# A four-layer graph network on eight cores: spread packs by 64-row tiles, the GAT left term and the allowed mask on VectorE, new orders

## The chip, the cores and the metric

The program runs on all 8 cores of one Trainium2 chip. Each core takes 2 of the 16 graphs and works alone; nothing is exchanged. The metric is device time in microseconds of the slowest core. One execution was also taken with the hardware profiler, and the trace of its slowest core (core 6) is read below. Engines: PE is TensorE, DVE is VectorE, ACT is ScalarE, POOL is GpSimd, SP is SyncE.

## The reference

Each graph has 512 nodes with 128 features and an integer relation matrix `adj`. Four layers follow each other, each with a residual and a layer norm:

```python
x = ln(x + transformer(x, adj))   # 8 heads of 16, softmax over allowed, FFN 128-512-128
x = ln(x + gat(x, adj))           # e = leaky(el[:,None] + er[None,:]); softmax where adj > 0
x = ln(x + relational(x, adj))    # sum over 4 relations of (adj == r) @ x @ W_r
x = ln(x + two_convs(x, adj))     # mean over adj == 1, root weight, ELU, twice
# allowed = (adj > 0) | (adj.T > 0) | eye
# el = (x @ W) @ a_left ; er = (x @ W) @ a_right
```

## The kernel before

The 512 nodes of a graph are 4 tiles of 128 rows. Every engine runs a list of pieces written out by hand (`PE_PROGRAM`, `ACT_PROGRAM`, `DVE_PROGRAM`, `POOL_PROGRAM`, `SP_PROGRAM`); a piece `attn.S.3@0` is role, name, number and graph. The two graphs are interleaved: while graph 0 is in attention, graph 1 is projected. Engines run their lists strictly in order and wait on semaphores.

Attention of a graph, in pieces:

- `next.proj.0/1/2` project x to q, k and v (one PSUM bank each, `A`). `x_turned` holds the transposed x of one graph at a time: graph 1's load is issued by SP after `next.proj.2@0`, and PE waits for it ahead of `next.proj.0@1`.
- `next.spread`: q and k of 8 heads stand in 4 pairs of 32 rows. A matmul with the selection matrix `spread` lays each pair out on 128 partitions (two heads of 64 rows, high and low parts), and ACT copies the bank into `q_pack` or `k_pack`. There are 8 packs a graph, each of two matmuls (high, low) on a tile of 32 rows of the array (L608).
- `attn.S.n`: two score matmuls on 64-row tiles (L621), whose row maxima DVE takes (L1107, `S.0` to `S.31`). `attn.M`: the maxima are turned (L628). `attn.T.n`: scores again, turned, with the maxima taken off (L644, L648); ACT takes exp (L910, `T.0` to `T.31`).
- The mask: for key tiles 1, 3, 5, 7 PE adds `barred` (L654); for tiles 0, 2, 4, 6 POOL multiplies the probabilities by `allowed` (L1368, four of 512 columns for each `attn.mask`). `allowed` is made from `barred` once a graph, on POOL (L1362).
- `attn.V.n`: probabilities times values, into `C_bank` (L669). `V.0` waits for the masks of tile 0.

Then `mid` (output projection, FFN, GAT) and `late` (relations, the two convolutions). `attn` of graph 1 runs beside `mid` of graph 0. In the GAT, PE computes er for all nodes (`gat_right`, L736) and el by matmuls with one column (L734); ACT copies el out (L940); DVE adds er and the mask and takes the maximum (`gat_max`, L1184), waiting for el.

POOL's list is in this order: `attn.allowed.0@0 next.adj.0@1 attn.mask.0@0`, then the masks, `mid.x.0@0`, `attn.allowed.0@1`, `attn.mask.0@1`. `next.adj.0@1` is the load of graph 1's adjacency (1 MB).

Of the kernel before, what the change touches and what calls it, by code (L numbers as in the profile page):

```python
# [68 lines left out]
def order(text):  # L69
# [21 lines left out]
    mid.turn_back.0@1 mid.wo.0@1 mid.turn_back.1@1 mid.wo.1@1 late.agg.0@0 mid.turn_z.0@1 late.agg.1@0 mid.ff1.0@1
    mid.ff1.1@1 late.aggb.0@0 late.aggb.1@0 mid.turn_z.1@1 mid.ff2.0@1 mid.ff2.1@1 late.agg.2@0 mid.ff1.2@1
    mid.ff1.3@1 late.agg.3@0 mid.ff2.2@1 mid.ff2.3@1 late.aggb.2@0 late.aggb.3@0 late.rel.0@0 late.rel.1@0
    late.rel.2@0 late.rel.3@0 mid.turn_y1.0@1 mid.turn_y1.1@1 mid.gat_right.0@1 mid.gat_right.1@1 late.turn_y3.1@0
    late.turn_y3.0@0 late.near1.0@0 late.near1b.0@0 late.near1b.1@0 late.root.0@0 late.near1.1@0 mid.gat_h.0@1
# [5 lines left out]
    late.rel.1@1 late.aggb.3@1 late.rel.2@1 late.rel.3@1 late.turn_y3.0@1 late.turn_y3.1@1 late.near1.0@1
    late.near1b.0@1 late.near1.1@1 late.root.0@1 late.near1b.1@1 late.near_w.0@1 late.near_w.1@1 late.turn_h1.0@1
    late.near2.0@1 late.near2b.0@1 late.turn_h1.1@1 late.near2b.1@1 late.near2.1@1 late.near2b.2@1 late.near2.2@1
    late.near2b.3@1 late.near2.3@1 late.near2.4@1 late.near2.5@1 late.root.1@1 late.near2b.4@1 late.near2b.5@1
    late.near_w.2@1 late.near_w.3@1
""")
ACT_PROGRAM = order("""
    next.proj.2@0 next.proj.0@1 next.proj.1@1 attn.M.0@0 next.spread.0@1 next.spread.1@1 attn.T.0@0 next.spread.2@1
    attn.T.1@0 next.spread.3@1 attn.T.2@0 attn.T.3@0 next.spread.4@1 next.spread.5@1 attn.T.4@0 attn.T.5@0
    next.spread.6@1 attn.T.6@0 attn.T.7@0 next.spread.7@1 attn.T.8@0 attn.T.9@0 attn.T.10@0 attn.T.11@0 attn.T.12@0  # L110
    attn.T.13@0 attn.T.14@0 attn.M.1@0 attn.T.15@0 attn.T.16@0 attn.T.17@0 attn.T.18@0 attn.T.19@0 attn.T.20@0
    attn.T.21@0 next.proj.2@1 attn.T.22@0 attn.C.0@0 attn.T.23@0 attn.T.24@0 attn.T.25@0 prep.fold.0@0 attn.T.26@0
    attn.T.27@0 attn.T.28@0 attn.T.29@0 attn.T.30@0 attn.M.0@1 attn.T.31@0 attn.T.0@1 attn.T.1@1 attn.C.1@0 attn.T.2@1
    attn.T.3@1 attn.T.4@1 attn.T.5@1 mid.back.0@0 attn.T.6@1 mid.back.1@0 attn.T.7@1 attn.T.8@1 mid.rstd.0@0
    attn.T.9@1 attn.T.10@1 mid.z.0@0 mid.rstd.1@0 attn.T.11@1 attn.T.12@1 attn.T.13@1 mid.ff1.0@0 mid.z.1@0
    mid.ff1.1@0 mid.ff1.2@0 attn.T.14@1 attn.M.1@1 attn.T.15@1 mid.ff1.3@0 attn.T.16@1 mid.rstd.2@0 attn.T.17@1
    attn.T.18@1 attn.T.19@1 mid.rstd.3@0 attn.T.20@1 attn.T.21@1 attn.T.22@1 attn.T.23@1 mid.rstd.4@0 attn.T.24@1
    attn.T.25@1 mid.rstd.5@0 mid.y1.0@0 attn.T.26@1 attn.T.27@1 mid.y1.1@0 attn.C.0@1 mid.el.0@0 mid.el.1@0
    attn.T.28@1 attn.T.29@1 mid.score.0@0 mid.score.1@0 mid.score.2@0 attn.T.30@1 mid.score.3@0 mid.h.1@0
    mid.gat_exp.0@0 mid.h.0@0 attn.T.31@1 mid.gat_exp.1@0 mid.gat_turn.0@0 mid.gat_exp.2@0 mid.gat_turn.1@0  # L120
    mid.gat_exp.3@0 mid.gat_turn.2@0 attn.C.1@1 mid.gat_turn.3@0 mid.rstd.6@0 mid.back.0@1 mid.high.0@0 mid.back.1@1
    mid.rstd.7@0 mid.rstd.0@1 mid.z.0@1 mid.high.1@0 mid.rstd.1@1 mid.ff1.0@1 mid.ff1.1@1 late.agg.0@0 late.agg.1@0
    mid.z.1@1 late.degree.0@0 mid.ff1.2@1 mid.ff1.3@1 mid.rstd.2@1 late.degree.0@1 mid.rstd.3@1 late.agg.2@0
    late.agg.3@0 mid.rstd.4@1 mid.rstd.5@1 mid.y1.0@1 mid.y1.1@1 late.rstd.0@0 mid.el.0@1 mid.el.1@1 late.rstd.1@0
    late.high.0@0 mid.score.0@1 late.high.1@0 late.y3.0@0 mid.score.1@1 mid.score.2@1 mid.score.3@1 late.near.0@0
    mid.h.0@1 mid.gat_exp.0@1 mid.h.1@1 mid.gat_exp.1@1 late.near.1@0 mid.gat_turn.0@1 mid.gat_turn.1@1
# [1331 lines left out]
```

## Time and profile before

| what | us |
|---|---|
| median of 3 runs | 207.04 (205.32 to 209.23) |
| the profiled execution | 204.92 |
| its span on the slowest core (6) | 203.1 |
| spans of the eight cores | 197.3 to 203.1 |
| PE busy on core 6 | 177.3 (87% of the span) |
| DVE, ACT, POOL busy | 142.1, 116.0, 70.0 |

The span runs from the first to the last instruction of a core; the execution holds 1.8 us more around it. Matmuls are pipelined and their ends modelled, so that a busy PE is not PE at its peak.

### The profile page before, as it was taken

Reading aid. Unit: us, or ns where it says so; the run is one execution under the profiler, and the core shown is the slowest. Engines: PE = TensorE matmul, PEld = TensorE weight load, DVE = VectorE, ACT = ScalarE, POOL = GpSimd, SP = SyncE. Lnnn points to the kernel's source line nnn. Section 1 sums busy time; section 2 is a strip of 40 time slices with the busy share of each in tenths; the row PEclk is TensorE's granted clock in tenths of the full one; section 3 lists DMA queues with packets and bytes.
Section 4 is the critical chain, followed back from the end, with each engine's and each line's share of the span. In section 5 each row is a group of like instructions: output and inputs, shape, how many; then the busy total and the mean of one; then the engine's idle time right before and its main releaser. Section 6 shows DMA issues by size and latency. Waiting matters only on the chain.

```text
span 203.1 us, 3127 instructions; the slowest of 8 cores (197.3 to 203.1 us)
## 1 busy us (share of the span) xinstructions
PE 177.3 (87%) x1020; PEld 107.0 (53%) x1028; DVE 142.1 (70%) x443; ACT 116.0 (57%) x273; POOL 70.0 (34%) x75
## 2 busy tenths in 40 slices
PE   7975899999999999499989899799969899996760
PEld 2332435456425345157724458477847797675550
DVE  4479962354998786835595677887888577575864
ACT  2371136443757646366658895589656984445631
POOL 4820474404481789969446100170000002000000
PEclk9999555555999999889999999999996999999997
DMA  5475828200000000000000000000000000000001
GB/s 134 65 115 143 269 105 153 56 0 0 0 5 0 2 2 0 3 0 0 0 3 0 2 0 5 0 0 0 3 0 2 0 3 0 0 27 28 0 0 53
DMA packets 2464, 5.99 MB, mean 29 GB/s; under 512 B 400, under 2 KB 912, under 8 KB 2192
## 3 DMA queue, kind: packets, MB, share of 16 engines
q0 software_dynamic: 720, 2.10, 6.2%
q1 hardware_dynamic: 1584, 3.43, 5.6%
q10 hardware_dynamic: 144, 0.26, 0.3%
q8 instruction: 8, 0.13, 0.3%
q14 instruction: 8, 0.07, 0.1%
HBM read 7.36 MB, written 0.52 MB: 39 GB/s over the span
## 4 chain that ended last, share of the span: by engine, by line
PE 68%; DVE 10%; DMA 7%; POOL 5%; issue 5%; ACT 4%; DVEq 0%; POOLq 0%; ACTq 0%
PE C_bank L669 7%; PE A_pair L608 4%; PE ring L621 3%; PE ring L789 3%; PE ring L644 3%; DMA codes<-adj 3%; PE A_pair L711 3%; POOL allowed L1362 3%; PE A_pair L720 3%; DMA wts<-weights 2%; POOL probs L1368 2%; PE B_bank L621 2%; PE B_bank L644 2%; PE ring L648 2%; PE C_bank L797 2%
## 5 line engine op out<-in xcount | busy, mean ns | idle before, releaser
L1368 POOL TENSOR_TENSOR probs<-probs,allowed 128x512 f32<-128x512 f32 x32 | 36.3, 1161 | 29.6 <-ACT probs L910 29.5
L1107 DVE CUSTOM_DVE_ANT_0 ring<-ring,barred 128x512 f32<-128x512 f32 x39 | 27.0, 713 | 12.0 <-PE ring L621 11.5
L910 ACT ACTIVATE probs<-ring 128x512 f32<-128x512 f32 x39 | 22.2, 594 | 12.7 <-PE ring L648 5.2
L1107 DVE CUSTOM_DVE_ANT_0 B_bank<-B_bank,barred 128x512 f32<-128x512 f32 x25 | 17.3, 717 | 9.8 <-PE ring L621 5.6
L910 ACT ACTIVATE probs<-B_bank 128x512 f32<-128x512 f32 x25 | 14.3, 595 | 12.4 <-PE B_bank L648 6.8
L1393 POOL TENSOR_TENSOR skip<-state,rows 128x512 f32<-128x512 f32 x2 | 2.5, 1268 | 53.2 <-DVE state L1134 53.2
L669 PE MATMUL C_bank<-probs,values 128*32 128x512 f32 x128 | 17.7, 632 | 2.9 <-POOL probs L1368 2.9
L1134 DVE TENSOR_SCALAR state<-state,moments,rstd 128x128 f32<-128x128 f32 x40 | 15.0, 419 | 3.3 <-ACT rstd L1013 3.1
L621 PE MATMUL ring<-k_pack,q_pack 64*128 64x512 f32 x39 | 15.0, 579 | 2.1 <-DVE maxima L1107 1.4
L1362 POOL TENSOR_SCALAR allowed<-barred 128x2048 bf16<-128x2048 bf16 x2 | 10.7, 5362 | 11.5 <-DVE barred L1072 11.4
L644 PE MATMUL ring<-q_pack,k_pack 64*128 64x512 f32 x39 | 13.6, 523 | 0.6 <-ACT probs L910 0.6
L1010 ACT ACTIVATE log_var<-moments,eps_tile 128x2 f32<-128x2 f32 x24 | 7.1, 295 | 10.1 <-DVE moments L1123 9.8
L621 PEld LDWEIGHTS ring<-k_pack,q_pack 64*128 64x128 f32 x39 | 5.8, 225 | 11.7 <-DVE maxima L1107 6.9
L1118 DVE BATCH_NORM_STATS2 stats<-state 128x6 f32<-128x128 f32 x48 | 11.4, 279 | 0.4
L648 PE MATMUL ring<-shift,hot 64*128 64x512 f32 x39 | 11.3, 433 | 0.0
L644 PEld LDWEIGHTS ring<-q_pack,k_pack 64*128 64x128 f32 x39 | 5.5, 204 | 10.6 <-issue 4.9
L621 PE MATMUL B_bank<-k_pack,q_pack 64*128 64x512 f32 x25 | 10.5, 529 | 0.2 <-DVE maxima L1107 0.2
L644 PE MATMUL B_bank<-q_pack,k_pack 64*128 64x512 f32 x25 | 9.8, 554 | 0.1
L1107 DVE DVE_READ_ACCUMULATOR2_ANT maxima<- 128x1 f32 x64 | 9.0, 141 | 0.0
L648 PE MATMUL B_bank<-shift,hot 64*128 64x512 f32 x25 | 8.3, 469 | 0.0
L1123 DVE BATCH_NORM_AGGREGATE moments<-stats 128x2 f32<-128x6 f32 x48 | 5.9, 163 | 2.2 <-issue 0.2
L621 PEld LDWEIGHTS B_bank<-k_pack,q_pack 64*128 64x128 f32 x25 | 4.4, 219 | 4.7 <-issue 2.9
(278 smaller groups left out, 443.5 us busy)
## 6 DMA issues: line engine op xcount, KB each, us to landing
wts<-weights SPq DMA_DIRECT2D x1, 1216.0 KB, 9.9
codes<-adj POOLq DMA_DIRECT2D x4, 256.0 KB, 6.9
codes<-adj POOLq DMA_DIRECT2D x1, 1024.0 KB, 10.4
rows<-vec_rows SPq DMA_DIRECT2D x1, 576.0 KB, 5.8
x_b<-x SPq DMA_DIRECT2D x2, 256.0 KB, 10.8
out<-state SPq DMA_DIRECT2D x4, 128.0 KB, 1.7
wts<-weights SPq DMA_DIRECT2D x1, 272.0 KB, 4.7
x_turned<-xT ACTq DMA_DIRECT2D x1, 256.0 KB, 4.9
```

Of the source, the lines that this page charges most:

```text
L608: last = nc.tensor.matmul(spread_bank(g, n), spread[rows_in_pair, ("q", "k").index(which), low, :], parts[low][rows_in_pair, :], start=(lo ...
L621: nc.tensor.matmul(bank_of(g, "S", i), pair_of(q_packs, g, h)[:, t * P:(t + 1) * P], pair_of(k_packs, g, h), start=True, stop=True, tile_p ...
L644: nc.tensor.matmul(bank, pair_of(k_packs, g, h)[:, kt * P:(kt + 1) * P], pair_of(q_packs, g, h), start=True, stop=False, tile_position=pla ...
L648: last = nc.tensor.matmul(bank, hot[at, half, :], shift[g][grp][at, :], start=False, stop=on_pool, tile_position=place_of(h))
L669: last = nc.tensor.matmul(C_bank[j * SLOT:(j + 1) * SLOT, :], values[g][:, kt, grp * GROUP + j, :], probs[n % 4][:, j, :], start=(kt == 0) ...
L910: nc.scalar.activation(probs[slot % 4][:, j, :], bank_of(g, "T", n), ACT.Exp, scale=SCALE).then_inc(exped, 1)
L1010: nc.scalar.activation(third(log_var[g][:, ts(h)]), moments[g][:, ts(h), 1:2], ACT.Ln, bias=eps_tile[:, :]).then_inc(log_ready[role], 1)
L1107: nc.vector.tensor_tensor_reduce(out=bank, in0=bank, in1=barred[g][:, t, :], scale=1.0, scalar=-3e38, op0=ALU.add, op1=ALU.max, accum_out= ...
L1118: last = nc.vector.bn_stats(stats[g][:, t, :], state[g][:, t, :])
L1134: last = nc.vector.tensor_scalar(rows_t, rows_t, moments[g][:, t, 0:1], rstd[g][:, t:t + 1], ALU.subtract, ALU.mult)
L1362: nc.gpsimd.tensor_scalar(allowed[:, :, :], barred[g][:, :, :], NEVER / 2, None, ALU.is_ge).then_inc(allowed_ready, 1)
L1368: nc.gpsimd.tensor_tensor(probs[n % 4][:, j, :], probs[n % 4][:, j, :], allowed[:, n % TILES, :], ALU.mult).then_inc(masked, 1)
```

## The change

Five things are edited.

- Graph 1's packs are spread in 4 pieces in place of 8 (`spread_two_pairs`). Two copies of the selection matrix, `wide_spread`, are laid out by POOL at the start, so that pairs 0 and 2 (or 1 and 3) of q or k are each selected by a matmul on a tile of 64 rows, the one on rows 0 to 63 and the other on rows 64 to 127, into the two banks of `A`. ACT copies both. Graph 0's packs are spread as before.
- `allowed` is made on DVE (`next.allowed`), after `attn.S.17` of each graph, and no longer on POOL.
- el is computed on DVE: a product of each row of the state with `left_row` and its sum (`mid.el`, 4 instructions a graph). PE's one-column matmuls and ACT's copies of el go. `gat_max` no longer waits for el, but `gat_top` and ACT's copy of h do. The fold of the weights computes the row by a matmul of 128 columns.
- POOL clears and fills `wide_spread` at its start: 2 memsets and 4 copies more, and one broadcast of `a_l`.
- All orders are written anew. POOL: `next.adj.0@1` comes first and `mid.x.0@0` ahead of `mask.6@0`, `mid.x.0@1` ahead of `mask.0@1`. PE: `next.proj.0@1` comes after `attn.S.6@0` (after `S.4` before), `V.0@0` and `V.1@0` ahead of `M.1@0`. DVE: `late.is_one.0@1` comes right ahead of `late.resid.0@1`. The load of x, one transfer a graph, stands in SP's list as before.

```diff
 PE_PROGRAM = order("""
-    attn.S.7@0 next.spread.0@1 next.proj.1@1 attn.S.8@0 attn.M.0@0 attn.S.9@0 next.spread.1@1 attn.T.0@0
+    attn.S.7@0 next.proj.1@1 attn.S.8@0 attn.M.0@0 next.spread.0@1 attn.T.0@0 attn.T.1@0 attn.S.9@0 attn.S.10@0
...
 POOL_PROGRAM = order("""
-    attn.allowed.0@0 next.adj.0@1 attn.mask.0@0 attn.mask.2@0 attn.mask.4@0 attn.mask.6@0 mid.x.0@0 attn.allowed.0@1
+    next.adj.0@1 attn.mask.0@0 attn.mask.2@0 attn.mask.4@0 mid.x.0@0 attn.mask.6@0 mid.x.0@1 attn.mask.0@1 mid.x1.0@0
...
+        wide_spread = [k_packs[1][:, 2 * odd + 1, :].rearrange("p (w l c) -> p w l c", w=2, l=2) for odd in range(2)]
+        left_row = x_turned[:, 0:P]
...
+            def spread_two_pairs(n):
+
+                odd, k = divmod(n, 2)
+                if n == 0:
+                    pe.wait_ge(wide_ready, 4)
+                    pe.wait_ge(qk_lo, 4)
+                else:
+                    pe.wait_ge(pack_in, 2 * PAIRS + 2 * n)
+                for low in range(2):
+                    for far in range(2):
+                        at = slice(far * ROWS_A_HEAD, (far + 1) * ROWS_A_HEAD)
+                        last = nc.tensor.matmul(A[far], wide_spread[odd][at, k, low, :], ((q_hi, q_lo), (k_hi, k_lo))[k][low][at, :],
+                                                start=(low == 0), stop=(low == 1), tile_position=(far * ROWS_A_HEAD, 0))
+                        if low == 1:
+                            last.then_inc(spread_done, 1)
...
-                    for i, t in enumerate(tiles_of(h)):
-                        nc.tensor.matmul(A[h][:, i:i + 1], turned[g][:, t * P:(t + 1) * P], gat_left[:, :],
-                                         start=True, stop=True)
...
+                if what == "spread" and g:
+
+                    odd, k = divmod(n, 2)
+                    for far in range(2):
+                        act.wait_ge(spread_done, 2 * PAIRS + 2 * n + (far + 1))
+                        nc.scalar.activation((q_packs, k_packs)[k][g][:, 2 * far + odd, :], A[far], ACT.Copy).then_inc(pack_in, 1)
...
+                if what == "allowed":
+                    if g:
+                        dve.wait_ge(masked, len(MASKED[0]) * GROUP)
+                    all_barred(dve, g)
+                    nc.vector.tensor_scalar(allowed[:, :, :], barred[g][:, :, :], NEVER / 2, None,
+                                            ALU.is_ge).then_inc(allowed_ready, 1)
...
+                if what == "el":
+                    if g == 0 and n == 0:
+                        dve.wait_ge(gat_w_ready, 1)
+                    alone(dve, normed["mid"][n], g * 4 + 3)
+                    for t in tiles_of(n):
+                        last = nc.vector.tensor_tensor_reduce(
+                            out=h_nat[g][:, t, :], in0=state[g][:, t, :], in1=left_row, scale=1.0, scalar=0.0, op0=ALU.mult,
+                            op1=ALU.add, accum_out=el[g][:, t:t + 1])
+                    last.then_inc(el_in[n], 1)
```

On PE, from the turn of graph 0's first maxima (`M.0@0`) to its second pair of `T`, this stood before (L608 is a spread matmul on 32 rows, L644 and L648 are `T`, L621 is `S`):

```order
L628 MATMUL B_bank<-wts,maxima 66x128 x4
L621 MATMUL B_bank<-k_pack,q_pack 128x512
L621 MATMUL ring<-k_pack,q_pack 128x512
L608 MATMUL A_pair<-k_hi,spread 128x512
L608 MATMUL A_pair<-k_lo,spread 128x512
L644 MATMUL ring<-q_pack,k_pack 128x512 x2
L648 MATMUL ring<-shift_0,hot 128x512 x2
L608 MATMUL A_pair<-q_hi,spread 128x512
L608 MATMUL A_pair<-q_lo,spread 128x512
```

And this stands there now (L605 is a spread matmul on 64 rows, read from `k_pack`, where `wide_spread` lies; L660 and L664 are `T`, L637 is `S`):

```order
L644 MATMUL B_bank<-wts,maxima 66x128 x4
L605 MATMUL A_pair<-q_hi,k_pack 128x512 x2
L605 MATMUL A_pair<-q_lo,k_pack 128x512 x2
L660 MATMUL B_bank<-q_pack,k_pack 128x512
L660 MATMUL ring<-q_pack,k_pack 128x512
L664 MATMUL B_bank<-shift_0,hot 128x512
L664 MATMUL ring<-shift_0,hot 128x512
L660 MATMUL ring<-q_pack,k_pack 128x512 x2
L664 MATMUL ring<-shift_0,hot 128x512 x2
L637 MATMUL B_bank<-k_pack,q_pack 128x512 x2
```

The two matmuls of each part now stand together for two tiles, and the spread moved ahead of the first `T`.

On POOL, around the second `allowed`, this stood before (`skip` and `x_b` are the pieces `mid.x`, L1368 the masks):

```order
L1368 TENSOR_TENSOR probs<-probs,allowed 128x512 [waits exped] x3
L1375 TENSOR_TENSOR ff_bias<-rows 128x128 [waits rows_ready,x_loaded0]
L1377 TENSOR_TENSOR skip<-x_b_0,rows 128x512 [waits ff_bias_ready]
L1380 TENSOR_TENSOR x_b_0<-x_b_0,rows 128x512 [waits x_bo_ready]
L1362 TENSOR_SCALAR allowed<-barred 128x2048 [waits allow,masked]
L1368 TENSOR_TENSOR probs<-probs,allowed 128x512 [waits exped,allowed_ready]
```

And this stands there now:

```order
L1411 TENSOR_TENSOR ff_bias<-rows 128x128 [waits rows_ready,x_loaded0]
L1413 TENSOR_TENSOR skip<-x_b_0,rows 128x512 [waits ff_bias_ready]
L1416 TENSOR_TENSOR x_b_0<-x_b_0,rows 128x512 [waits x_bo_ready]
L1404 TENSOR_TENSOR probs<-probs,allowed 128x512 [waits exped,allowed_ready]
L1404 TENSOR_TENSOR probs<-probs,allowed 128x512 [waits exped] x3
L1413 TENSOR_TENSOR skip<-x_b_1,rows 128x512 [waits x_loaded1]
L1416 TENSOR_TENSOR x_b_1<-x_b_1,rows 128x512 [waits x_bo_ready]
L1404 TENSOR_TENSOR probs<-probs,allowed 128x512 [waits exped,allowed_ready]
```

The mask of tile 6 of graph 0 moved behind graph 0's `mid.x`, and graph 1's `mid.x` ahead of the first mask of graph 1.

## Rows read from the trace of the kernel before

**Rows 1.** The page: TensorE's granted clock, in tenths, in 40 slices of 5.1 us.

```profile
PEclk9999555555999999889999999999996999999997
```

**Rows 2.** Busy time by stage on core 6; behind POOL the granted clock, DMA share, GB/s.

```profile
20.00:26.70 6.70, 5.99 (x11) 2.07 (x10) 5.89 (x18) 0.69 (x1) 3.75 (x1) 0.50 0.90 287
26.70:50.30 23.60, 23.27 (x70) 12.74 (x71) 10.79 (x30) 11.28 (x21) 9.10 (x8) 0.50 0.26 48
...
53.70:69.70 16.00, 15.60 (x103) 6.43 (x105) 13.86 (x39) 9.99 (x22) 9.04 (x8) 1.00 0.01 2
69.70:84.90 15.20, 12.16 (x81) 5.83 (x81) 12.27 (x35) 8.59 (x18) 13.03 (x9) 1.00 0.00 1
84.90:88.10 3.20, 3.19 (x13) 0.89 (x14) 1.01 (x5) 0.07 (x1) 3.04 (x3) 0.50 0.02 5
```

**Rows 3.** Cores 0 and 6, 13 to 54 us: busy time and granted clock.

```profile
core 0: us, PE busy (x) PEld busy (x) DVE busy (x) ACT busy (x) POOL busy (x), PEclk, DMA share, GB/s
13.00:54.00 41.00, 37.64 (x153) 17.50 (x154) 30.48 (x89) 18.84 (x35) 19.91 (x14) 0.75 0.35 90
...
core 6: us, PE busy (x) PEld busy (x) DVE busy (x) ACT busy (x) POOL busy (x), PEclk, DMA share, GB/s
13.00:54.00 41.00, 37.20 (x115) 18.36 (x120) 26.90 (x77) 16.81 (x31) 15.12 (x10) 0.63 0.37 93
```

**Rows 4.** Cores 0 and 6: span and mean granted clock.

```profile
core 0: 197.3 us, clock 0.925
...
core 6: 203.1 us, clock 0.902
```

**Rows 5.** The chain that ended last, 29 to 34 us: start, duration, what.

```profile
29.22 1.15 PE A_pair L608 x2
30.36 0.72 PE ring L644
31.08 0.43 PE ring L648 x2
31.51 2.00 PE A_pair L608 x4
```

**Rows 6.** POOL in order of time; the bracket is the idle time before.

```profile
28.38 0.63 POOL L1318 DMA_DIRECT2D codes<-adj  x1
...
74.82 5.36 POOL L1362 TENSOR_SCALAR allowed<-barred 128x2048 bf16<-128x2048 bf16 x1
80.27 4.49 POOL L1368 TENSOR_TENSOR probs<-probs,allowed 128x512 f32<-128x512 f32 x4
84.72 1.27 POOL L1377 TENSOR_TENSOR skip<-x_b,rows 128x512 f32<-128x512 f32 x1
```

**Rows 7.** PE in order of time, 84 us and the GAT of graph 0.

```profile
84.91 1.94 PE L669 MATMUL C_bank<-probs,values 128*32 128x512 f32 x8 [2.88 <-POOL probs L1368]
...
110.89 0.51 PE L734 MATMUL A_pair<-gat_left,turned 128*128 128x1 f32 x4
111.26 0.68 PE L736 MATMUL A_pair<-turned,gat_right 128*128 128x256 f32 x2
```

**Rows 8.** DVE in order of time.

```profile
82.69 2.15 DVE L1134 TENSOR_SCALAR state<-state,moments,rstd 128x128 f32<-128x128 f32 x2
...
89.73 0.60 DVE L1134 TENSOR_SCALAR state<-state,moments,rstd 128x128 f32<-128x128 f32 x2
...
113.20 0.69 DVE L1184 CUSTOM_DVE_ANT_0 big_b<-A_pair,barred 128x512 f32<-128x512 f32 x1 [2.63 <-ACT el L940]
...
118.38 0.68 DVE L1059 TENSOR_SCALAR barred<-codes 128x2048 bf16<-128x2048 bf16 x1
```

**Rows 9.** The load of graph 1's turned x and its first projection, in order of time.

```profile
15.74 0.33 SPq L534 DMA_DIRECT2D x_turned<-xT  x1
...
19.21 1.34 PE L582 MATMUL A_pair<-x_turned,wts 128*128 128x512 f32 x2 [1.90 <-DMA x_turned<-xT]
```

**Rows 10.** The page: DMA issues, KB each, us from issue to landing.

```profile
codes<-adj POOLq DMA_DIRECT2D x1, 1024.0 KB, 10.4
```

More of the change, by code:

```diff
@@ L91 @@
[L91 to L95, printed above, removed]
@@ L101 @@
[L101 to L105, printed above, removed]
+    attn.S.0@0 attn.S.1@0 attn.S.2@0 attn.S.3@0 next.proj.2@0 attn.S.4@0 attn.S.5@0 attn.S.6@0 next.proj.0@1
@@ L110 @@
[L110 to L114, printed above, removed]
@@ new lines @@
+    mid.moments.1@0 attn.S.26@1 attn.S.27@1 mid.apply.1@0 attn.S.28@1 attn.no_edge.0@0 attn.S.29@1 attn.S.30@1
+    attn.S.31@1 mid.resid.2@0 mid.stats.2@0 mid.moments.2@0 mid.apply.2@0 mid.resid.3@0 mid.stats.3@0 mid.moments.3@0
+    mid.resid.4@0 mid.stats.4@0 mid.apply.3@0 mid.moments.4@0 mid.resid.5@0 mid.stats.5@0 mid.apply.4@0
+    mid.moments.5@0 mid.apply.5@0 mid.el.0@0 mid.gat_max.0@0 mid.gat_max.1@0 mid.gat_max.2@0 mid.gat_max.3@0
+    mid.leaky.0@0 mid.el.1@0 mid.gat_top.0@0 mid.gat_top.1@0 mid.leaky.1@0 mid.leaky.2@0 late.is_one.0@0
@@ new lines @@
+    mid.leaky.3@1 mid.gat_inv.0@1 late.elu.1@0 late.rest.0@0 mid.gat_inv.1@1 mid.resid.6@1 mid.stats.6@1 late.rest.1@0
+    mid.moments.6@1 late.part3.0@0 mid.apply.6@1 mid.resid.7@1 late.part3.1@0 mid.low.0@1 mid.stats.7@1 late.root.1@0
+    mid.moments.7@1 mid.apply.7@1 mid.low.1@1 late.pre.2@0 late.pre.3@0 late.elu.2@0 late.resid.2@0 late.elu.3@0
+    late.degree.0@1 late.resid.3@0 late.stats.3@0 late.stats.2@0 late.moments.3@0 late.moments.2@0 late.apply.2@0
+    late.apply.3@0 late.is_one.0@1 late.resid.0@1 late.stats.0@1 late.resid.1@1 late.moments.0@1 late.stats.1@1
@@ L607, in spread_heads @@
                 for low in range(2):
[L608 removed]
+                    last = nc.tensor.matmul(spread_bank(n), spread[rows_in_pair, ("q", "k").index(which), low, :],
                                             parts[low][rows_in_pair, :], start=(low == 0), stop=(low == 1),
@@ L1347, in _ @@
                                         ALU.add).then_inc(hot_ready, 1)
+            for odd in range(2):
+                nc.gpsimd.memset(wide_spread[odd].bitcast(F32), 0.0).then_inc(wide_zeroed, 1)
+            pool.wait_ge(wide_zeroed, 2)
+            pool.wait_ge(spread_ready, 4)
+            for pair in range(PAIRS):
+                at = slice(pair * SLOT, (pair + 1) * SLOT)
+                nc.gpsimd.tensor_copy(wide_spread[pair % 2][at, :, :, :], spread[at, :, :, :]).then_inc(wide_ready, 1)
+            pool.wait_ge(wide_ready, PAIRS)
             for g in range(GRAPHS):
```

201 lines of the change are left out of this document (98 added, 103 removed).

## Prediction

> **What bounds the kernel now.** I read the views in this order. The slices of the granted clock come first, as PE is the busiest engine: from about 20 to 50 us the clock stands at 5 tenths, that is at the 1.2 GHz level, and nearly everywhere else at 2.4 GHz [rows 1]. The table by stage says what PE does there: from 26.7 to 50.3 us it is busy 23.27 of 23.60 us, at 0.50 [rows 2]. So this stretch is bound by PE at half clock, while DVE (10.79) and ACT (11.28) idle for half of it. From 53.7 to 69.7 PE is again nearly gapless (15.60 of 16.00), at 1.00, with DVE close behind it (13.86) [rows 2]. From 69.7 to 84.9 PE has 3.0 us of gaps, and POOL is the fullest engine (13.03 of 15.20); 3.2 us at 0.50 follow at once [rows 2]. Rows of POOL and PE name the cause: `allowed` of graph 1 holds POOL for 5.36 us from 74.82, the four masks of tile 0 run from 80.27 to 84.76, and `V.0@1` starts at 84.91 after 2.88 us in which PE waited for them [rows 6, 7].
>
> That the half clock sets the span is seen between cores that run the same program. Over 13 to 54 us core 0 has a mean clock of 0.75 and core 6 of 0.63 [rows 3]; with two levels this is 20.5 and 30.3 us at half clock (twice 0.25 and 0.37 of 41). Their spans are 197.3 and 203.1 us [rows 4]: 5.8 us for 9.8 us, some 0.6 us for each us at half clock. I take 0.5, which is what PE loses.
>
> **The change part by part.** The sum is made against core 6, 203.1 us, with 1.8 us around it.
>
> Packs. Before, two first packs take 1.15 us each and three times four matmuls take 2.00 [rows 5] (one first pack at 23.6 and two fours at 35.1 and 39.9 repeat the rows shown): 8.3 us, all in the chain, all at half clock. A piece now has the shape of a `T`: two matmuls on 64 rows for the two halves of the array, then two more. Such a `T` took 0.72 + 0.43 = 1.15 us at the same clock [rows 5]. Four pieces are 4.6 us, so **-3.7**. Ends: 0, if the halves do not overlap, and -3.7. ACT copies eight banks as before; `T.0` and `T.1` stand behind the first piece on PE and cover its two copies, other `S` and `T` the rest. `wide_spread` costs POOL six instructions at its start, ahead of the first score: nothing.
>
> The clock. With the packs shorter, PE reaches the end of this stage sooner, but at half clock until the clock comes back. Before, on core 6 it came back at 50.3, 8.6 us behind the last pack; on core 0 the whole half-clock time was 9.8 us shorter [rows 3]. I take the end of the half clock as 5 us earlier than the shorter packs alone would put it, **-2.5**, with ends of 0 (nothing but the packs) and -5.5 (11 us earlier, just beyond core 0's shortening). Here a rule can be weighed. PE was busy for 23.27 of 23.60 us and the clock stayed at 0.50 [rows 2]. The Trainium skill, page "TensorE: Matmul & The Clock Gate", section "What's actually happening", says that the throttled state is the default and that activity of the PE releases it. By that rule the clock would return as soon as PE runs without gaps; the trace does not agree for busy time as the profile counts it.
>
> First stage, 13 to 27 us. PE now has two more pairs of scores ahead of graph 1's first projection, whose wait for the turned x was 1.90 us [rows 9]; but the load is also issued a pair later, and DVE's maxima pace the stage either way. I take 0, with ends of -1.9 and +0.7 (the new `allowed` on DVE, below).
>
> `allowed`. On DVE an operation of this shape and type, 128x2048 bf16, takes 0.68 us [rows 8] against 5.36 on POOL [rows 6]. On POOL graph 1's masks no longer wait for it. POOL's line from the last mask of graph 0 is then `mid.x.0@1` (two of 1.27 [rows 6]) and the masks (4.49), and `mid.x.0@0` has moved ahead of `mask.6@0`, some 3 us. POOL is thereby 5.4 us shorter in the stage, and the wait of 2.88 goes: **-2.9**, ends 0 and -2.9. What is late next in front of `V.0@1` is PE's own line. The 3.2 us at half clock came right behind that gap, so without it **-1.6**, ends 0 and -1.6.
>
> What it costs: `allowed@1` waits on DVE until all 16 masks of graph 0 are done, as it overwrites the tile they read. Queued behind it on DVE are `S.18@1` and the rest, and PE waits for these to free banks. `mask.6@0` now comes up to 3 us later, behind `mid.x.0@0`, against a DVE that gets to this point at about the same time as before. DVE also waits for POOL's work: a pair of 128x128 operations took 2.15 us while the masks ran and 0.60 without [rows 8]. I take **+1.0**, ends 0.7 (the operation itself) and +3.7 (the full 3 us and it).
>
> el. For graph 0 PE loses two sets of one-column matmuls, 0.37 us each (110.89 to 111.26 [rows 7]), and DVE, which waited 2.63 us for ACT's el [rows 8], starts `gat_max` at the end of `gat_right` instead, some 0.4 us sooner: **-1.1**. For graph 1 DVE itself is late, as two el of the second half stand ahead of `gat_max`; I take 0. An el is a quarter of the columns of a `gat_max` of 0.69 us [rows 8], so between 0.17 and 0.69 each; I take 0.3, as a fixed part is likely. Ends for both graphs together: +2.4 (four of 0.69 on the path, less the 0.4) and -2.2 (the same gain in both).
>
> Orders. `late.is_one.0@1` now stands ahead of `late.resid.0@1` on DVE, where the chain runs: **+0.7** by the 0.68 us of an operation of that shape [rows 8], ends 0 and 0.7. Other moves I take at nothing, between -1.5 and +1.5, the size of the smaller waits shown.
>
> The sum: -3.7 - 2.5 - 2.9 - 1.6 + 1.0 - 1.1 + 0.7 = -10.1. That is a span of 193.0 and an execution of 194.8, which I give as 195. The median of the runs stands 2.1 us above this execution; I add nothing for it and leave it to the range.
>
> **The rivals.** (A) The clock returns soon. For it: core 0 shows the half clock can be 9.8 us shorter with the old packs already [rows 3]; the packs of 32 rows, in which it stayed low, are gone. Against: no stretch of core 6's 23.6 us shows it. If the half clock ends 8 us sooner than I take, 4 us more go: 191. The rule on the clock gate above would give this one.
>
> (B) The change doesn't do what it says: the two 64-row tiles of a piece run one after the other, a piece costs 2.00 us as four matmuls did, and with it the clock's gain goes: 195 + 3.7 + 2.5 = 201. Against: `T` pairs of the same tiles do overlap [rows 5].
>
> (C) Slower: a collision of transfers. Graph 1's adjacency was issued at 28.38, behind `allowed` [rows 6]; now POOL issues it some 11 us sooner, when eight scores are done, at about the time at which SP issues the turned x. It took 10.4 us by itself [rows 10], and DMA already moves 287 GB/s from 20 to 26.7 [rows 2]. PE's projection waits for the turned x in order, with all scores behind it. SP's own loads keep DMA at that rate until about 26.7 and it falls to 48 GB/s behind them [rows 2]; the 1 MB of the adjacency adds 3.7 us at 287 GB/s. If x landed last of all that, at about 31 in place of 19.2 [rows 9], PE, which got there at 17.3 and has two score pairs more ahead of it now, so about 21, would wait 10 us and lose the clock's 2.5 too: 207.5. It decides from a landing at about 31 on. Against: the x came in 3.5 us with other loads queued behind it [rows 9]. The Trainium skill, page "DMA: Bandwidth & Descriptors", section "Issuing engines are not separate DMA queues", says that DMAs of different engines run on the same 16 DMA engines and interleave; by it x would come later but not last, and the sum would hold with a wait of a microsecond or two. No row here shows both together.
>
> **How the numbers follow.** My forecast, 193 to 198, has 0.50; A, 187 to 193, 0.25; B or its like (a new wait that takes half of the gain), 198 to 203, 0.14; C, 203 and over, 0.11. The range leaves out 0.1 at each side: 188 to 203. About 2% is what a measurement of this kernel can tell from no change, here 202.9 and 211.2. Faster by over 2%: 0.50 + 0.25 + 0.14 less a little, 0.86; slower, the far part of C, 0.04; the same, 0.10.
>
> **What would show it.** In the changed profile: four spread pieces of 1.1 to 1.2 us at half clock, or about 0.6 at full; a half-clock stretch in the slices that ends by 45 us on the slowest core; no wait of PE for masks in front of `V.0@1`, and no half clock behind it; `allowed` at about 0.7 us on DVE; `gat_max` right behind `gat_right`. I am wrong if the half clock is as long as before, if PE waits at graph 1's first projection for many microseconds, or if DVE stands at `allowed@1` for over 3 us.

## The result, and the profile after

The changed kernel takes 194.97 us (median of 4 runs, 194.42 to 195.78) against 207.62 us (median of 4 runs, one more than before the prediction, 205.32 to 209.23) for the kernel before: a ratio of 0.948, 95% interval 0.944 to 0.952. Ratios and intervals leave out slow executions (one die's cores over 1% longer than the other's at a lower clock, or over 1.5% above the fastest), among them five of the six of run 4 below, four of the six of run 5 and the profiled ones of run 2, run 5 and the kernel before; medians and ranges hold all. Its profiled execution took 194.94 us with a span of 193.1 us on the slowest core, now core 7, against 204.92 and 203.1 on core 6. The total came out as forecast (195), but not by the steps of the forecast: one of them missed by 6.9 us, and the others together by as much the other way, which is luck.

The granted clock in 40 slices, now of 4.8 us (answers to [rows 1]):

```profile
PEclk9996555999999999999999999999975999999996
```

The long stretch at 5 tenths is three slices in place of six and ends by 34 us; a short dip at about 145 us and the one at the end have counterparts before. By stretch, core 7, with the columns of [rows 2]: the wait for the turned x, then from the first turn of maxima of graph 0 to that of graph 1, from there to `V.0@1`, and from there to the second turn of graph 1:

```profile
19.00:28.68 9.68, 2.58 (x7) 1.21 (x7) 4.75 (x17) 0.60 (x1) 0.00 (x0) 0.50 0.91 182
34.34:67.05 32.71, 31.61 (x190) 15.23 (x191) 27.12 (x76) 22.74 (x45) 20.22 (x19) 1.00 0.02 6
67.05:77.69 10.64, 10.64 (x78) 5.29 (x76) 8.87 (x24) 6.95 (x14) 8.26 (x7) 1.00 0.00 1
77.69:88.64 10.95, 10.88 (x67) 7.30 (x66) 8.67 (x28) 8.18 (x20) 6.88 (x8) 1.00 0.01 1
```

PE stands idle for most of the first row and is nearly gapless at full clock in the other three. PE in order of time, core 7: graph 1's first projection, the first turn of maxima, the first spread piece, and `V.0@1` (answers to [rows 5, 7, 9]):

```profile
28.68 2.08 PE L582 MATMUL A_pair<-x_turned,wts 128*128 128x512 f32 x2 [6.94 <-DMA x_turned<-xT]
34.34 0.63 PE L644 MATMUL B_bank<-wts,maxima 128*66 128x128 f32 x4 [0.49 <-DVE maxima L1130]
35.14 0.50 PE L605 MATMUL A_pair<-q_hi,k_pack 64*128 64x512 f32 x2 [0.17 <-DVE k_lo L1114]
35.44 0.43 PE L605 MATMUL A_pair<-q_lo,k_pack 64*128 64x512 f32 x2
...
77.69 1.06 PE L685 MATMUL C_bank<-probs,values 128*32 128x512 f32 x8
```

The wait for x is 6.94 us where it was 1.90 [rows 9]; the spread piece takes 0.73 us, at full clock; and `V.0@1` has no wait in front of it where it had 2.88 [rows 7]. The issues of the two loads of graph 1 and POOL's masks, core 7 (answers to [rows 6, 9]):

```profile
19.00 0.33 SPq L534 DMA_DIRECT2D x_turned<-xT  x1
...
17.27 0.58 POOL L1351 DMA_DIRECT2D codes<-adj  x1 [0.69 <-PE ring L637]
...
63.38 4.51 POOL L1404 TENSOR_TENSOR probs<-probs,allowed 128x512 f32<-128x512 f32 x4
...
72.64 3.40 POOL L1404 TENSOR_TENSOR probs<-probs,allowed 128x512 f32<-128x512 f32 x3 [0.23 <-ACT probs L929]
```

The adjacency is issued 1.73 us ahead of the turned x; the masks of tile 0 of graph 1 end at 76.04, 1.65 us before `V.0@1`. The time from issue to landing, core 7 (answers to [rows 10]; x took 3.4 us on core 6 before):

```profile
codes<-adj POOLq DMA_DIRECT2D x1, 1024.0 KB, 10.6
...
x_turned<-xT SPq DMA_DIRECT2D x1, 256.0 KB, 9.6
```

DVE, core 7: `allowed` of graph 1, the first el, the first `gat_max` (answers to [rows 8]), and what stands behind `is_one.0@1` in the late part:

```profile
68.05 1.62 DVE L1108 TENSOR_SCALAR allowed<-barred 128x2048 bf16<-128x2048 bf16 x1
...
99.20 0.28 DVE L1216 CUSTOM_DVE_ANT_0 h_nat<-state,x_turned 128x128 f32<-128x128 f32 x1
...
101.72 0.69 DVE L1207 CUSTOM_DVE_ANT_0 big_b<-A_pair,barred 128x512 f32<-128x512 f32 x1 [2.01 <-issue]
...
171.89 0.42 DVE L1268 TENSOR_TENSOR state<-C_bank,skip 128x256 f32<-128x256 f32 x1 [0.46 <-PE C_bank L810]
```

`allowed` starts 0.16 us after the last mask of graph 0 ended (67.89), with no idle time of DVE before it, `gat_max` follows `gat_right.1@0` (which ends at 101.54), and behind `is_one.0@1` (which ends at 171.43) DVE still waits for PE.

Put together by stretch, slowest core before (6) against slowest core after (7), from the starts of the same PE pieces in the two traces:

| stretch | before | after | difference |
|---|---|---|---|
| start to first turn of maxima, `M.0@0` | 27.4 | 34.3 | +6.9 |
| to `M.0@1` (the middle stretch, with the packs) | 42.1 | 32.7 | -9.4 |
| to `V.0@1` | 15.4 | 10.6 | -4.8 |
| to graph 0's first GAT sum | 35.9 | 33.3 | -2.6 |
| to the end | 82.3 | 82.1 | -0.2 |

So the questions are why x came late, what it cost, and why the middle stretch lost 9.4 us where the sum had 6.2 for packs and clock together.

### The profile page after: what moved, and what is told of

It is laid out like the page before. It is cut to its first block, busy times and chain, and to the rows that moved or that the text cites. A ratio compares the mean times of both kernels' runs of the same rounds, so it can differ in the third digit from the quotient of the medians.

```text
span 193.1 us, 3133 instructions; the slowest of 8 cores (187.7 to 193.1 us)
## 1 busy us (share of the span) xinstructions
PE 165.7 (86%) x1012; PEld 101.3 (52%) x1012; DVE 142.6 (74%) x461; ACT 114.2 (59%) x269; POOL 65.4 (34%) x80
## 4 chain that ended last, share of the span: by engine, by line
PE 61%; DVE 16%; DMA 11%; issue 5%; ACT 5%; DVEq 0%; POOLq 0%; ACTq 0%
PE C_bank L685 7%; DMA x_turned<-xT 5%; PE A_pair L736 4%; DMA codes<-adj 3%; DVE state L1157 3%; DMA wts<-weights 3%; PE ring L802 3%; PE ring L637 3%; PE ring L660 3%; PE B_bank L660 2%; DVE stats L1141 2%; PE B_bank L559 2%; PE A_pair L727 2%; PE C_bank L810 2%; PE B_bank L810 2%
## 5 line engine op out<-in xcount | busy, mean ns | idle before, releaser
L1130 DVE CUSTOM_DVE_ANT_0 ring<-ring,barred 128x512 f32<-128x512 f32 x44 | 29.8, 715 | 2.3 <-PE B_bank L637 0.9
L929 ACT ACTIVATE probs<-ring 128x512 f32<-128x512 f32 x36 | 20.4, 603 | 9.6 <-PE ring L670 5.0
L929 ACT ACTIVATE probs<-B_bank 128x512 f32<-128x512 f32 x28 | 16.0, 596 | 3.0 <-PE B_bank L670 2.3
L1130 DVE CUSTOM_DVE_ANT_0 B_bank<-B_bank,barred 128x512 f32<-128x512 f32 x20 | 13.8, 708 | 4.7 <-PE B_bank L637 2.6
L637 PE MATMUL ring<-k_pack,q_pack 64*128 64x512 f32 x44 | 15.2, 502 | 2.2 <-DVE maxima L1130 1.4
L685 PE MATMUL C_bank<-probs,values 128*32 128x512 f32 x128 | 16.2, 601 | 0.0
L1157 DVE TENSOR_SCALAR state<-state,moments,rstd 128x128 f32<-128x128 f32 x40 | 13.6, 385 | 2.5 <-ACT rstd L1030 2.1
L660 PE MATMUL ring<-q_pack,k_pack 64*128 64x512 f32 x36 | 12.2, 454 | 0.5 <-ACT probs L929 0.2
L637 PEld LDWEIGHTS ring<-k_pack,q_pack 64*128 64x128 f32 x44 | 6.2, 196 | 10.7 <-issue 4.9
L1422 POOL TENSOR_TENSOR skip<-state,rows 128x256 f32<-128x256 f32 x4 | 4.0, 1008 | 21.5 <-DVE state L1157 21.5
L660 PE MATMUL B_bank<-q_pack,k_pack 64*128 64x512 f32 x28 | 10.9, 459 | 0.0
L664 PE MATMUL ring<-shift,hot 64*128 64x512 f32 x36 | 10.6, 391 | 0.0
L582 PE MATMUL A_pair<-x_turned,wts 128*128 128x512 f32 x4 | 3.2, 886 | 7.3 <-DMA x_turned<-xT 7.3
L664 PE MATMUL B_bank<-shift,hot 64*128 64x512 f32 x28 | 9.4, 403 | 0.0
L637 PE MATMUL B_bank<-k_pack,q_pack 64*128 64x512 f32 x20 | 8.3, 522 | 0.4 <-ACT probs L929 0.4
L1114 DVE SCALAR_TENSOR_TENSOR q_lo<-A_pair,cols,q_hi 128x512 fp32r<-128x512 f32 x2 | 1.5, 751 | 9.2 <-ACT q_hi L906 9.2
## 6 DMA issues: line engine op xcount, KB each, us to landing
codes<-adj POOLq DMA_DIRECT2D x1, 1024.0 KB, 10.6
```

Source lines behind the costliest of these rows:

```text
L637: nc.tensor.matmul(bank_of(g, "S", i), pair_of(q_packs, g, h)[:, t * P:(t + 1) * P], pair_of(k_packs, g, h), start=True, stop=True, tile_p ...
L660: nc.tensor.matmul(bank, pair_of(k_packs, g, h)[:, kt * P:(kt + 1) * P], pair_of(q_packs, g, h), start=True, stop=False, tile_position=pla ...
L664: last = nc.tensor.matmul(bank, hot[at, half, :], shift[g][grp][at, :], start=False, stop=on_pool, tile_position=place_of(h))
L685: last = nc.tensor.matmul(C_bank[j * SLOT:(j + 1) * SLOT, :], values[g][:, kt, grp * GROUP + j, :], probs[n % 4][:, j, :], start=(kt == 0) ...
L929: nc.scalar.activation(probs[slot % 4][:, j, :], bank_of(g, "T", n), ACT.Exp, scale=SCALE).then_inc(exped, 1)
L1130: nc.vector.tensor_tensor_reduce(out=bank, in0=bank, in1=barred[g][:, t, :], scale=1.0, scalar=-3e38, op0=ALU.add, op1=ALU.max, accum_out= ...
```

## Experiments

The **middle stretch** below is always from the first to the third turn of maxima on PE (`M.0@0` to `M.0@1`), which holds nearly the same work in all kernels (with the new orders a pair of scores, `S.8@1`, and the first spread piece are inside it that stood outside before). Each kernel was timed beside the kernel before on the same chip. The latter's median lay between 206.06 and 207.62 us, so differences between medians of two runs are sure to 1 or 2 us only.

**1. Adjacency behind the turned x** (the changed kernel).

```diff
                     pool.wait_ge(scored, 8)
+                    pool.wait_ge(xT_loaded, 32)
                     nc.gpsimd.dma_start(both_codes[g][:, :, :, :].rearrange("p t w n -> p (t w n)"),
```

> The changed kernel, but POOL issues graph 1's adjacency only once graph 1's turned x has landed. Theory 1 (the two loads collide, and the wait costs what it is long): x lands some 3.5 us after its issue, PE waits 0 to 2 us at graph 1's first projection instead of 4.5 to 7.4, the half clock ends as much earlier, and the time is some 5 us lower, about 190. Theory 2 (the wait pays for the clock): x comes as early, but PE's clock stays at half until about 45 us as it did in the kernel before, the spread pieces take 1.1 us each, and the time is 193 to 197. Theory 3 (x is late for another reason, the loads queued behind it on SP): PE waits 5 us or more as now and the time stays at 195.

Measured: 190.0 us (189.79 to 190.59), ratio 0.921 (0.916 to 0.925). x took 2.6 to 4.0 us, PE waited 0.0 to 1.6 us, and the middle stretch was 32.6 to 33.5 us on the eight cores, as in the changed kernel (32.6 to 33.5). The half clock ended at 27 to 32 us. The slowest core, 2: the first projection, and the landing of x:

```profile
23.20 2.07 PE L582 MATMUL A_pair<-x_turned,wts 128*128 128x512 f32 x2 [1.31 <-DMA x_turned<-xT]
...
x_turned<-xT SPq DMA_DIRECT2D x1, 256.0 KB, 4.0
```

Theory 1 holds, theories 2 and 3 fall: the early adjacency delays x, and the middle stretch is as long without the wait as with it.

**2. Adjacency first, in the kernel before.**

```diff
-    attn.allowed.0@0 next.adj.0@1 attn.mask.0@0
+    next.adj.0@1 attn.allowed.0@0 attn.mask.0@0
```

> The kernel before, with the one edit that POOL issues graph 1's adjacency ahead of the first allowed. Theory 1 (collision, the wait costs what it is long): PE waits some 6 to 8 us at graph 1's first projection in place of 1 to 3, the half clock lasts as long behind it as before, and the time rises by about 5 us to 212. Theory 2 (the wait pays for the clock): the same wait, but the clock is back by about 35 us in place of 41 to 50, the old spread pieces run at full clock, and the time stays at 207 or falls to 203. Theory 3 (the early adjacency does not delay x): no longer wait and 207 to 208.

Measured: 206.18 us against 206.51, ratio 0.997 (0.994 to 1.001). SP's issue of x, POOL's of the adjacency, graph 1's first projection, and the two landing times, core 6:

```profile
15.56 0.33 SPq L534 DMA_DIRECT2D x_turned<-xT  x1
...
16.32 0.59 POOL L1318 DMA_DIRECT2D codes<-adj  x1 [4.29 <-PE B_bank L621]
...
19.49 1.18 PE L582 MATMUL A_pair<-x_turned,wts 128*128 128x512 f32 x2 [2.77 <-DMA x_turned<-xT]
...
codes<-adj POOLq DMA_DIRECT2D x1, 1024.0 KB, 16.7
x_turned<-xT SPq DMA_DIRECT2D x1, 256.0 KB, 3.9
```

The wait is as theory 3 has it, 1.1 to 2.8 us on the eight cores (1.0 to 2.8 in the kernel before). But here x is issued 0.73 to 0.76 us ahead of the adjacency on all cores, where in the changed kernel it is issued 1.73 us behind it. So moving the adjacency early is not enough for the collision. What differs is which of the two goes first; that became a theory of its own, tried in run 3.

**3. The turned x issued first** (the changed kernel; the adjacency stays early).

```diff
-    attn.S.3@0 next.proj.2@0 attn.S.4@0
+    next.proj.2@0 attn.S.3@0 attn.S.4@0
```

> The changed kernel with one piece moved on PE: the value projection of graph 0, behind which SP issues graph 1's turned x, stands ahead of the fourth pair of scores again, as in the kernel before. POOL still issues the adjacency first thing in its list, but its eight scores are now done after that projection. Theory 1 (of the two loads, the one issued first is served first): x is issued some 0.5 to 1 us ahead of the adjacency, lands 2.6 to 4 us later, PE's wait at graph 1's first projection is under 2 us, and the time is 188 to 191. Theory 2 (the adjacency delays x whenever both are under way): x takes 7 us or more, the wait stays at 4 us or more, 194 to 196.

Measured: 187.74 us (187.29 to 188.13), ratio 0.911 (0.906 to 0.916). This version beats both kernels; its interval lies clear of the changed kernel's 0.944 to 0.952. The same issues and the projection, core 1:

```profile
17.06 0.33 SPq L534 DMA_DIRECT2D x_turned<-xT  x1
...
18.09 0.58 POOL L1351 DMA_DIRECT2D codes<-adj  x1 [1.94 <-PE ring L637]
...
21.88 2.07 PE L582 MATMUL A_pair<-x_turned,wts 128*128 128x512 f32 x2
```

No core waits for x. Over the eight cores x takes 2.6 to 4.2 us where it is issued 0.73 to 1.03 us ahead, and 7.3 to 10.1 us where it is issued 1.73 us behind; the adjacency takes 14.4 to 17.4 and 8.3 to 11.5 us. Theory 1 holds, with a time just under its 188 to 191: x is early where it is issued first and late where it is issued second; a lead under 0.73 us was not tried. The edit gains 7.2 us (194.97 against 187.74). Not all of that is the collision: x is also issued 0.8 to 3.2 us earlier than in the changed kernel, core by core, and taking away the collision alone, in run 1, gained 5.0.

**4. Spread matmuls of 32 rows** (the changed kernel; same count, same order, half the rows).

```diff
-                        at = slice(far * ROWS_A_HEAD, (far + 1) * ROWS_A_HEAD)
+                        row = (2 * far + odd) * SLOT
+                        at = slice(row, row + SLOT)
...
-                                                tile_position=(far * ROWS_A_HEAD, 0))
+                                                tile_position=(row, 0))
```

> The changed kernel, but each spread matmul of graph 1 reads 32 rows (its own pair) and not 64, in the same order: high of both pairs, then low of both. Theory 1 (what overlaps is matmuls on different tiles of the array that stand next to each other, whatever their width): pieces of 0.57 us at full clock as now, and 195. Theory 2 (the width of 64 rows is needed): the four matmuls of a piece run one after the other, 0.9 to 1.0 us a piece at full clock, 1.6 us more in all, 196.5 to 199 if the clock comes back later for it.

Measured: 201.24 us (197.09 to 202.62, 6 runs) against 206.51; no ratio can be given, and the profiled one is the fastest. A piece takes as long as in the changed kernel: on core 5, at full clock, 0.72 to 0.74 us from its first start to its last end (0.63 to 0.96 there), so the width is not needed for the overlap. The 0.57 us of the expectations fits a piece counted to the start of the next matmul. But on cores 0, 2 and 7 the clock stands at 1.2 GHz up to 50 or 51 us, and their middle stretch is 38.7 to 40.4 us in place of 33. From the first turn of maxima to the third, core 7:

```profile
31.00:71.20 40.20, 39.89 (x191) 18.59 (x192) 27.20 (x76) 22.98 (x45) 20.19 (x19) 0.75 0.03 10
```

These are the same instructions as in the row 34.34:67.05 above, and as many but for one record (191 on PE for 190). Theory 1 is right on the pieces and wrong on the time; theory 2 is wrong on the pieces. Neither had the clock as the cause.

**5. The 32-row matmuls with no wait for x** (run 1 and run 4 together).

> The kernel whose adjacency waits for the turned x, with spread matmuls that read 32 rows and not 64, so that neither a wait for x nor longer pieces are in play. Theory 1 (matmuls on 32 rows keep the clock down or let it fall): on several cores the clock is at 1.2 GHz until 40 us or later, with pieces at the same 0.57 us where it is up, and the time is 194 to 198. Theory 2 (the three cores of the other 32-row run were chance): half clock ends by 32 us on every core and the time is 190.

Measured: 194.23 us, ratio 0.948 (0.937 to 0.958), against 0.921 (0.916 to 0.925) with 64 rows. The profiled execution is again the fastest of six (193.98). On six of its eight cores the clock was at 1.2 GHz from 35 to 37 us, and on five of them until 45 us or later; in run 1 none was behind 32 us. Core 0 with 64 rows (run 1), then with 32 rows, in stretches of 4 us:

```profile
30.00:34.00 4.00, 3.67 (x20) 1.79 (x17) 3.34 (x9) 3.67 (x9) 2.72 (x3) 1.00 0.97 174
34.00:38.00 4.00, 4.00 (x26) 2.31 (x25) 2.71 (x8) 3.24 (x8) 1.80 (x2) 1.00 0.52 154
38.00:42.00 4.00, 3.78 (x30) 1.44 (x27) 2.81 (x8) 3.10 (x6) 3.31 (x3) 1.00 0.00 0
```

```profile
30.00:34.00 4.00, 3.72 (x18) 1.98 (x20) 3.43 (x10) 3.59 (x7) 1.55 (x2) 1.00 1.02 201
34.00:38.00 4.00, 3.67 (x15) 1.32 (x14) 1.71 (x7) 2.17 (x4) 2.95 (x3) 0.58 0.73 199
38.00:42.00 4.00, 4.00 (x16) 1.50 (x14) 2.18 (x8) 2.17 (x4) 0.00 (x0) 0.50 0.00 0
```

At 30 us both are at full clock and PE is equally busy; with 32 rows the clock then falls and stays down while PE is busy for the whole of the last row. Theory 1 holds.

**6. The width alone, in the kernel before.** Graph 1's eight pieces read 64 rows, with zeros in the selection matrix for the other pair; POOL makes these matrices as in the change. Orders and tiles stay.

```diff
-                rows_in_pair = slice(pair * SLOT, (pair + 1) * SLOT)
+                rows_in_pair = slice(pair // 2 * ROWS_A_HEAD, (pair // 2 + 1) * ROWS_A_HEAD)
+                chosen = wide_spread[pair % 2]
...
-                                            tile_position=(pair * SLOT, 0))
+                                            tile_position=(rows_in_pair.start, 0))
```

> The kernel before with one edit: graph 1's eight spread pieces read 64 rows (the selection matrix has zeros for the other pair) and not 32. Orders, the count of matmuls and the tile on which high and low follow each other stay as they were, so nothing overlaps that did not before. Theory 1 (matmuls on 32 rows keep the clock down, whatever the order): the half clock ends by 35 us on most cores in place of 41 to 51, the stretch from the first to the third turn of maxima falls from 38.7 to 42.3 us to about 36, and the time to 200 to 203. Theory 2 (the clock comes back earlier only through the overlap and the new order): the half clock ends at 41 to 51 us as before and the time stays at 206 to 208.

Measured: 196.19 us (195.99 to 196.76) against 206.06, ratio 0.952 (0.944 to 0.961): by this edit alone nearly as fast as the whole change. The clock in 40 slices, then core 1 from the first to the third turn of maxima, and its `V.0@1`:

```profile
PEclk9995569999999997899999998899978999999996
...
28.70:60.90 32.20, 31.25 (x186) 15.18 (x187) 27.27 (x73) 22.29 (x44) 22.06 (x18) 1.00 0.18 34
...
76.28 1.94 PE L678 MATMUL C_bank<-probs,values 128*32 128x512 f32 x8 [2.89 <-POOL probs L1385]
```

The half clock ends at 24 to 28 us (on core 5 the clock falls once more, from 31.6 to 35.0), in place of 41 to 51, and the middle stretch is 32.1 to 32.8 us in place of 38.8 to 42.3. The wait at `V.0@1` is still there. Theory 1 holds, with more effect than it expected. On cores 1, 2, 5 and 7 the clock is back before the first spread piece of graph 1 starts, so it is not the 64-row matmuls that bring it back: with them it is not held down.

**7. High and low of a tile next to each other** (the changed kernel, the two loops of a piece exchanged).

```diff
-                for low in range(2):
-                    for far in range(2):
+                for far in range(2):
+                    for low in range(2):
```

> The changed kernel with its 64-row spread matmuls, but ordered high and low of the near tile, then high and low of the far tile, as the kernel before did with its pairs. Theory 1 (it is the order that lets them overlap): the low of a tile waits for its high, only the middle two can overlap, 0.7 to 1.0 us a piece at full clock, 0.5 to 1.7 us more in all, 195.5 to 197. Theory 2 (the width alone does it): 0.57 us a piece as now, 195.

Measured: 195.98 us, ratio 0.949 (0.943 to 0.956). The first piece of core 5 takes 0.74 us:

```profile
34.96 0.50 PE L605 MATMUL A_pair<-q_hi,k_pack 64*128 64x512 f32 x2 [0.23 <-DVE k_lo L1114]
35.27 0.43 PE L605 MATMUL A_pair<-q_lo,k_pack 64*128 64x512 f32 x2
```

Its four pieces took 0.74, 0.98, 0.62 and 0.75 us, in the changed kernel 0.74, 0.96, 0.63 and 0.73 on the same core. That is theory 2. No difference in the time that is clear of the intervals (0.944 to 0.952 for the changed kernel): the order inside a piece does not matter here. Four matmuls that all used one tile, as in the kernel before, took 2.00 us at half clock [rows 5]; there the high and low of q and of k of one pair follow each other.

**8. `allowed` on POOL again** (the changed kernel; of the edit POOL's list is shown, shortened, and the operation itself moves from DVE's list and code to POOL's).

```diff
-    next.adj.0@1 attn.mask.0@0 ... mid.x.0@0 attn.mask.6@0 mid.x.0@1
+    next.adj.0@1 attn.allowed.0@0 attn.mask.0@0 ... mid.x.0@0 attn.mask.6@0 attn.allowed.0@1 mid.x.0@1
```

> The changed kernel with allowed made on POOL again, behind the adjacency's issue for graph 0 and right behind the last mask of graph 0 for graph 1. Theory 1 (the 5.4 us on POOL stand in front of graph 1's first masks): PE waits 3 to 4 us for masks ahead of V.0 of graph 1, some clock is lost behind the wait, DVE gains back 0.7 to 1.6 us of its own operation, 197.5 to 200. Theory 2 (the other orders, not the place of allowed, took the wait away): no wait there and 194 to 195.5.

Measured: 199.35 us, ratio 0.966 (0.960 to 0.972). Core 3: POOL's `allowed` and masks, PE's `V.0@1`, and the clock behind it:

```profile
68.47 5.36 POOL L1398 TENSOR_SCALAR allowed<-barred 128x2048 bf16<-128x2048 bf16 x1
...
76.52 4.50 POOL L1404 TENSOR_TENSOR probs<-probs,allowed 128x512 f32<-128x512 f32 x4
...
81.17 1.07 PE L685 MATMUL C_bank<-probs,values 128*32 128x512 f32 x8 [2.92 <-POOL probs L1404]
...
83.00:89.00 6.00, 6.00 (x20) 3.19 (x19) 3.54 (x13) 2.63 (x6) 0.92 (x2) 0.51 0.00 0
```

Theory 1: the wait is back on all eight cores (2.87 to 2.96 us) and the half clock behind it on seven, and 4.4 us are lost (194.97 to 199.35).

**9. el on PE and ACT again** (the changed kernel; PE's one-column matmuls, ACT's copies, and `gat_max` waiting for el, of which one line is shown).

```diff
-                            dve.wait_ge(gat_right_done[h], g + 1)
+                            dve.wait_ge(el_in[h], g + 1)
```

> The changed kernel with el computed by PE's one-column matmuls and copied by ACT again, and the maxima of the GAT waiting for el as before. Theory 1 (the el edit is what made the stretch from graph 1's second maxima to graph 0's first GAT sum 2.9 us shorter): that stretch is 25 us again in place of 22.4, and the time is 197 to 198. Theory 2 (the edit is worth 1.1 us as in the sum, the rest is the new order): 195.5 to 196.5, the stretch 23 to 24 us.

Measured: 196.68 us, ratio 0.953 (0.946 to 0.959). Core 3, PE's last one-column matmuls of graph 0, `gat_right`, and `gat_max`:

```profile
102.39 0.61 PE L752 MATMUL A_pair<-gat_left,turned 128*128 128x1 f32 x4
102.85 0.68 PE L754 MATMUL A_pair<-turned,gat_right 128*128 128x256 f32 x2
...
104.01 0.69 DVE L1214 CUSTOM_DVE_ANT_0 big_b<-A_pair,barred 128x512 f32<-128x512 f32 x1 [3.24 <-ACT el L964]
```

From graph 1's second turn of maxima to graph 0's first GAT sum it takes 22.9 us on every core, against 22.4 in the changed kernel and 25.3 in the kernel before. This is nearer to theory 2: the edit gives 0.5 us of that stretch, and the other 2.4 stay when it is undone. The medians differ by 1.7 us, though the two intervals overlap (0.944 to 0.952 and 0.946 to 0.959).

## Why the total was right though steps of it were wrong

**What bounds.** That the stretch at half clock sets the span held: the middle stretch is where the change and run 6 win. The 10.1 of the sum fit the 10.0 between the two profiled executions; the medians lie 12.7 apart, as the sum starts from an execution below the median, so the 195 owes something to that start too.

**Packs, -3.7.** The four pieces do overlap as their shape says (rival B did not come) and take 3.0 us on core 7, against 8.3 before. But they run at full clock, where I had priced them at half, and most of the gain does not need the overlap: run 6 has no overlap that was not there before, and its middle stretch (32.1 to 32.8) is no longer than that of the changed kernel (32.6 to 33.5, with a pair of scores and a spread piece more in it).

**The clock, -2.5 with an end of -5.5: wrong in size and in reason.** The step let the clock come back earlier because the stage is shorter. Runs 4 to 6 show another cause: the width of the spread matmuls. With 32 rows the clock stays down or falls again, in the changed kernel too (on three of eight cores in run 4, on six in run 5); with 64 rows, in the kernel before and with nothing else changed on PE, it is back by 28 us on every core (one falls again for 3.4 us) and 9.9 us are gone (206.06 to 196.19). POOL's work on the wide matrices, which run 6 adds as well, is not the cause: it stands in runs 4 and 5 too. Packs and clock together were to give 6.2; the middle stretch lost 9.4.

Rival A had the event (a clock that returns soon) and gave it 0.25. Its reason against, that no stretch of core 6 showed it, was no reason: every spread matmul of graph 1 in that trace covered 32 rows. The half clock also outlasts them: in the kernel before the clock comes back 3.6 to 9.4 us behind the last of them on the eight cores, 8.8 on core 6. This is the last one of core 6, and then a stretch with none:

```profile
41.30 0.62 PE L608 MATMUL A_pair<-k_lo,spread 32*128 32x512 f32 x1
...
42.00:50.00 8.00, 8.00 (x30) 5.03 (x31) 4.11 (x12) 2.66 (x5) 2.26 (x2) 0.50 0.00 0
```

By the Trainium skill, page "TensorE: Matmul & The Clock Gate", section "What's actually happening", activity releases the throttle. These rows do not agree as the profile counts activity: PE is busy for 8.00 of 8.00 us at 0.50 here, and for 4.00 of 4.00 in run 5. What the runs show is that with 64 rows in place of 32 the clock comes back earlier and, but for one core of run 6, stays, and that busy time does not tell the two apart. Why, they do not show: graph 1's 32-row matmuls always stand among scores on 64 rows, and whether it is their rows or the change from one tile shape to the other was not tried. Nor was graph 0's spread, which keeps 32 rows in every kernel here.

**First stage, 0 (-1.9 to +0.7): wrong, +6.9.** The step left PE's wait for x as it was; it grew from 1.90 to 6.94 us. This is rival C's collision, which I gave 0.11. It had the place and, at 28.6 us, nearly the landing (31), but it also took away the clock's gain, and run 1 shows the middle stretch as long without the wait as with it. With the collision gone the 0 holds: in run 1 the first turn of maxima stands at 24.9 to 28.9 us on the eight cores, in the kernel before at 24.9 to 29.1. What I had not seen is the order. `next.proj.2@0`, behind which SP issues x, stood ahead of `S.3@0` and now stands behind it, so that POOL's issue comes 1.73 us ahead of SP's; by runs 2 and 3 it is this, and not the early adjacency as such, that makes x late. The Trainium skill, page "DMA: Bandwidth & Descriptors", section "Issuing engines are not separate DMA queues", says that such transfers interleave. The trace agrees that they share: the adjacency goes from 8.3-11.5 to 14.4-17.4 us where x and SP's other loads go ahead of it. But the microsecond or two that I read out of it for x is not borne out: issued second, x landed 0.3 to 0.9 us behind the adjacency on every core, some 5 to 6 us late, and issued first it lost nothing.

**`allowed`, -2.9 - 1.6 + 1.0 = -3.5: held.** Undone, 4.4 us come back, with the wait (2.92 on core 3) and the half clock behind it. The cost on DVE was 1.62 us, inside the bounds, though I had the operation itself at 0.68; the wait for masks that would have made it 3.7 did not come, by a margin of 0.1 to 0.2 us on every core that the step had not worked out, which is luck.

**el, -1.1 in graph 0's GAT: 0.5.** `gat_max` stands right behind `gat_right`, as said, but undoing the edit brings back 0.5 us there on every core (run 9). The 1.7 us between the medians is more than that, and its interval is too wide to say where the rest lies.

**`is_one.0@1`, +0.7: wrong, 0.** DVE waits 0.46 us for PE behind it, so the operation fills idle time.

By stretch the sum closes like this: the start came out 6.9 us worse than in the sum, the middle stretch 3.2 better (9.4 for 6.2), the two stretches to the GAT sum 2.8 better (4.8 and 2.6 for 2.9, 1.6 and 1.1 less 1.0), the end 0.9 better (0.2 gained where `is_one` was to cost 0.7). That 6.9 stands against 6.9 is luck. The 2.8 are partly the new order, which moves a pair of graph 1's scores ahead of `M.0@1`; what the orders gave apart from that was not tried.

## What to carry to other kernels

Where a stretch of dense matmuls stays at half clock, see how many rows they cover before pricing them, and where it is 32, try covering 64 rows with zeros in the selection matrix: it is the same number of matmuls, and it was worth 5% of the kernel here. Where two engines issue loads at about the same time, see to it that the one that is waited for is issued first; 0.7 us ahead was enough here, and less was not tried. And a total that fits proves no step: only the stretches, each against its own term, show what happened.
